# Router logits as f32 products, wider gate and split key products, key scaling on another engine, new orders: one tuned kernel on one core

## The chip, the cores and the metric

One core of a Trainium2 chip runs the whole kernel as one program. The metric is device time in microseconds (us) of that program; lower is better. The engines are TensorE (PE for products, PEld for its weight loads), VectorE (DVE), ScalarE (ACT), GpSimd (POOL) and the queue that issues DMAs (SP). They run side by side and wait for each other with semaphores.

## The reference, cut to what matters

A macaron block on x of shape (4, 512, 128): a mixture-of-experts layer, a gated recurrent attention layer, and the same mixture of experts again, each on a layer norm of x and each added to x.

```
def ffn(x):                                   # 8 experts, top 2
    probs = softmax(x @ Wr.T); topv, topi = top_k(probs, 2)
    combine = sum(topv[..., None] * one_hot(topi, 8), axis=2)
    for e in range(8):
        y_e = gelu(x @ W1[e] + b1[e]) @ W2[e] + b2[e]
        out += combine[..., e, None] * y_e

def attn(x):
    xn = rms_norm(x) * rms_w
    z, x_gate, K, V = split(xn @ in_proj_w + in_proj_b)      # 256, 256, 256 and 32 columns
    x_conv = silu(conv4(x_gate))
    gates = x_conv @ gate_w + gate_b                         # 7 x 16 = 112 columns
    ...                                                      # cbar, sbar, beta and others from the gates
    K = K / (norm(K) + 1e-6); Q = x_conv @ Q_w, normalized in the same way
    for each token:                                          # 16 heads, state S of 2 x 16
        Sd = rotate_and_decay(S); pred = Sd . k
        S = Sd + beta * (v - pred) * k;  retrieved = S . q
    y = group_norm(retrieved @ readout_w) * silu(z) + D_param * x_conv
    return x + y @ out_w

x = x + 0.5 * ffn(layernorm(x))
x = x + attn(layernorm(x))
x = x + 0.5 * ffn(layernorm(x))
```

## The kernel before, in words

The 2048 tokens are worked on as eight tiles of 512. Tiles 0 to 3 belong to the first mixture of experts and to the attention layer: tile n holds tokens 128n to 128n+127 of all four sequences, since the recurrence runs along the sequence. Tiles 4 to 7 are the second mixture of experts, one sequence each, and start only when the attention of all tokens is done, since the group norm needs a whole sequence.

A tile of experts on TensorE is 35 steps `chunk(n, q)`: step q makes 128 hidden columns (`up`, three f32r products of 512 columns, from a high and a low part of x and of W1) and, with a lag of three steps, the output of an earlier block (`down`, four f32 products of 128 columns). ScalarE applies GELU to each block, VectorE multiplies each expert's output with its weight and adds it (`combine`, L1633). Ahead of a tile, VectorE normalizes x (`ffn_norm`), TensorE turns it (`turn`, L1047), ScalarE copies it to SBUF (`turned_x`, tiles 0 to 3 only), VectorE splits it into the two parts (`ffn_split`, L1596 and L1598), and TensorE makes the router's logits from both parts (`route`, through `split_mm`, L1039 to L1041). VectorE finds the two best experts (`router_max`, `router`), and TensorE turns the weights (`weights_T`, L1060) for the bias product `bias2` (L1065).

The attention steps of one tile are laid between the expert steps of the next tiles. On TensorE: `keys` (L1141: a bias product over 64 rows, `two` by `brow`; L1142: the f32 product, 288 columns for K and V), `branch` (L1123), `conv` (L1132), `gates` (L1149: a bias product; L1151: 112 columns), `queries` (L1159), `skip` (L1168), `turned` (L1181), `logs` (L1188), `angles` (L1194), `dots_of` (L1225), `lanes` (L1098), `lanes_of` (L1106), `out_of` (L1234). On GpSimd: `sums` (L476, residual), `keys` (L494, K times its inverse norm) and `scaled` (L501, twice a tile), besides short powers for the norms (L411, L414). On VectorE: `att_head` to `att_inputs` for the gates' arithmetic, `att_bands` (L1740), `att_band`, `att_solve` (L1827, L1829) and the scan itself: 32 blocks of four tokens a tile, four dependent instructions each (L1838 to L1841), in eight `segment`s; then `att_read` (L1856 to L1860), `out_turn` and `out_back`. VectorE's calls stand in one order written out by hand, and so do those of TensorE, ScalarE and GpSimd; two banks of PSUM are handed round in the order of the list PLAN.

SyncE issues all DMAs in its own order: weights, x of the next tile, the gated branch and the residual to HBM and back, the output.

The change touches `route`, `chunk`, `turned_x`, `keys`, `gates`, `turned`, `lanes`, `sums`, `scaled`, `att_loss`, `att_inputs`, `att_band`, `att_read`, `split2` and the four orders.

Of the kernel before, what the change touches and what calls it, by code (L numbers as in the profile page):

```python
# [20 lines left out]
ALU = mybir.AluOpType  # L21
ACT = mybir.ActivationFunctionType
F32 = mybir.dt.float32
# [74 lines left out]
def macaron(nc, x, cols_d, rows_d, const_d, wr_d, w1_d, w2_d, b2_d, win_d, gw_d, qw_d, ro_d, ow_d, out):  # L98
    with ExitStack() as ctx:
# [16 lines left out]
        wrh, wrl = sb("wrh", [P, E], F32R), sb("wrl", [P, E], F32R)  # L116
# [5 lines left out]
        gw = sb("gw", [P, CC, NG * H])  # L122
# [14 lines left out]
        def bias_row(name):  # L137
# [108 lines left out]
        const_ready, bias_ready, wr_split, w1_high, w1_split = (sem(n) for n in ("const_ready", "bias_ready", "wr_split", "w1_high", "w1_split"))  # L246
# [9 lines left out]
        m_full = sem("m_full")  # L256
        FREE = {k: sem("free_" + k) for k in ("turnx", "wT", "g", "z", "gates", "logs", "o", "rT", "retT", "dx", "theta")}
# [5 lines left out]
        zb_load, zs_store, sel_ready, mL_ready, qd0_ready, bp_ready, gk_ready, xk_ready, g_ready, xm_ready, turned_ready = (  # L263
            sem(n) for n in ("zb_load", "zs_store", "sel_ready", "mL_ready", "qd0_ready", "bp_ready", "gk_ready", "xk_ready", "g_ready",
                             "xm_ready", "turned_ready"))
        bands_ready, bands_begun, pq_ready, starts_ready, bu_ready, rms_chain = (sem(n) for n in ("bands_ready", "bands_begun", "pq_ready", "starts_ready", "bu_ready", "rms_chain"))
# [20 lines left out]
            (-1, "turn_q1", "turned"), (-1, "logs", "logs"), (-1, "turn_k0", "turned"), (-1, "turn_k1", "turned"), (-1, "theta", "theta"), (-1, "dots0", "pq"),  # L287
# [59 lines left out]
        def _(sp):  # L347
# [24 lines left out]
            for dst, src in ((gw, gw_d), (qw, qw_d), (ow, ow_d)):  # L372
                sp.dma_start(dst[:], src.rearrange("(c p) n -> p c n", p=P)).then_inc(ld_win, 16)
# [32 lines left out]
        def _(pool):  # L406
# [18 lines left out]
            for e in range(E):  # L425
                if e == 5:
                    x_scale(1)
# [1813 lines left out]
```

## Time and profile before

| | before |
|---|---|
| median of 3 runs (lowest to highest) | 759.36 us (756.79 to 760.47) |
| the profiled execution: its time, its span | 759.25 us, 757.5 us |
| TensorE products busy, share of the span | 681.1 us, 90% |
| VectorE busy | 458.6 us, 61% |
| ScalarE busy | 389.5 us, 51% |
| GpSimd busy | 85.4 us, 11% |

The time of an execution is longer than its span, in which the engines' instructions lie. Products are pipelined, so a row's duration of one product overlaps with the next one's, and the distance between starts tells what it costs. An f32 product shows as two records, an f32r product or a transpose as one. The busy share is a mean over stages with different limits.

### The profile page before, as it was taken

Reading aid. Unit: us, or ns where it says so; the run is one execution under the profiler, and the core shown is the slowest. Engines: PE = TensorE matmul, PEld = TensorE weight load, DVE = VectorE, ACT = ScalarE, POOL = GpSimd, SP = SyncE. Lnnn points to the kernel's source line nnn. Section 1 sums busy time; section 2 is a strip of 40 time slices with the busy share of each in tenths; the row PEclk is TensorE's granted clock in tenths of the full one; section 3 lists DMA queues with packets and bytes.
Section 4 is the critical chain, followed back from the end, with each engine's and each line's share of the span. In section 5 each row is a group of like instructions: output and inputs, shape, how many; then the busy total and the mean of one; then the engine's idle time right before and its main releaser. Section 6 shows DMA issues by size and latency. Waiting matters only on the chain.

```text
span 757.5 us, 11233 instructions
## 1 busy us (share of the span) xinstructions
PE 681.1 (90%) x4022; PEld 544.7 (72%) x4022; DVE 458.6 (61%) x1631; ACT 389.5 (51%) x666; POOL 85.4 (11%) x113
## 2 busy tenths in 40 slices
PE   4999999999999999979793586967999999999997
PEld 3899669877688776877452443234899899999897
DVE  4313226589899898978988998863342434434311
ACT  2544557966569854785654530011543543543542
POOL 2246101210011310020400300001010000000000
PEclk9999899999999999999897698977999999999999
DMA  6120010000000001000000010001000200200000
GB/s 202 57 71 1 1 42 15 1 0 15 29 15 1 1 1 39 5 0 1 1 29 1 17 39 1 0 0 43 1 1 1 56 1 1 56 1 1 15 1 15
DMA packets 17766, 14.76 MB, mean 19 GB/s; under 512 B 1384, under 2 KB 14384, under 8 KB 17712
## 3 DMA queue, kind: packets, MB, share of 16 engines
q1 hardware_dynamic: 17712, 14.05, 6.4%
q8 instruction: 32, 0.52, 0.3%
q14 instruction: 22, 0.18, 0.1%
HBM read 9.86 MB, written 4.19 MB: 19 GB/s over the span
## 4 chain that ended last, share of the span: by engine, by line
PE 38%; DVE 18%; issue 2%; ACT 1%; POOL 1%; DVEq 0%; POOLq 0%; ACTq 0%
PE y_ps L1084 17%; PE h_ps L1039 5%; PE h_ps L1041 4%; PE h_ps L1040 4%; DVE pr L1838 2%; DVE pr L1840 2%; DVE X L1841 2%; DVE cb L1839 2%; DVE prod L1740 1%; PE m_ps L1234 1%; PE m_ps L1132 1%; PE m_ps L1253 1%; DVE qT L1856 1%; PE m_ps L1123 1%; DVE rL L1858 1%
## 5 line engine op out<-in xcount | busy, mean ns | idle before, releaser
L1084 PEld LDWEIGHTS y_ps<-w,hb 128*128 128x128 f32 x2048 | 265.1, 192 | 29.5 <-ACT hb L578 9.4
L1084 PE MATMUL y_ps<-w,hb 128*128 128x128 f32 x2048 | 268.6, 276 | 6.3 <-ACT hb L578 6.2
L578 ACT ACTIVATE hb<-h_ps,cols 128x512 f32<-128x512 f32 x256 | 170.1, 688 | 157.3 <-PE h_ps L1041 156.6
L1039 PE MATMUL h_ps<-xh,w1h 128*128 128x512 f32 x256 | 125.7, 491 | 0.0
L1633 DVE SCALAR_TENSOR_TENSOR acc<-y_ps,comb,acc 128x128 f32<-128x128 f32 x240 | 67.4, 344 | 85.1 <-PE y_ps L1084 84.2
L1040 PE MATMUL h_ps<-xh,w1l 128*128 128x512 f32 x256 | 102.4, 400 | 0.0
L1041 PE MATMUL h_ps<-xl,w1h 128*128 128x512 f32 x256 | 102.3, 400 | 0.0
L547 ACT ACT_TABLE_LOAD x57 | 73.1, 1283 | 1.8 <-PEq L2233 0.8
L1071 PE MATMUL h_ps<-const 128*128 128x512 f32 x82 | 46.9, 695 | 14.1 <-DVE X L1841 10.6
L1041 PEld LDWEIGHTS h_ps<-xl,w1h 128*128 128x128 f32 x256 | 49.3, 192 | 11.8
L1039 PEld LDWEIGHTS h_ps<-xh,w1h 128*128 128x128 f32 x256 | 50.1, 196 | 5.3 <-ACT hb L578 1.7
L1040 PEld LDWEIGHTS h_ps<-xh,w1l 128*128 128x128 f32 x256 | 50.0, 196 | 2.4 <-issue 1.0
L1071 PEld LDWEIGHTS h_ps<-const 128*128 128x128 f32 x82 | 15.3, 212 | 43.0 <-DVE X L1841 27.9
L1838 DVE TENSOR_TENSOR pr<-X,G 128x68 f32<-128x68 f32 x128 | 37.5, 293 | 5.3
L1626 DVE TENSOR_TENSOR acc<-xin,m_ps 128x512 f32<-128x512 f32 x8 | 5.5, 688 | 53.9 <-PE m_ps L1065 53.6
L1840 DVE TENSOR_TENSOR pr<-X,cb 128x80 f32<-128x80 f32 x128 | 33.2, 260 | 4.4
L1841 DVE TENSOR_REDUCE X<-pr 128x16 f32<-128x80 f32 x128 | 30.5, 238 | 4.4
L1839 DVE TENSOR_REDUCE cb<-pr 128x4 f32<-128x68 f32 x128 | 28.7, 224 | 4.4
L1132 PE MATMUL m_ps<-xg,cw 128*128 128x512 f32 x64 | 28.9, 603 | 0.0
L618 ACT ACTIVATE xnT<-X 128x256 f32<-128x256 f32 x8 | 5.4, 674 | 44.5 <-DVEq L1845 44.5
L411 POOL TENSOR_SCALAR rstd<-mv 128x4 f32<-128x4 f32 x12 | 3.2, 266 | 189.6 <-DVE mv L1581 189.6
L411 POOL TENSOR_SCALAR grs<-gvr 128x2 f32<-128x2 f32 x4 | 0.9, 230 | 201.5 <-DVE gvr L1911 201.5
(308 smaller groups left out, 900.1 us busy)
## 6 DMA issues: line engine op xcount, KB each, us to landing
w1s<-in_w SPq DMA_DIRECT2D x8, 256.0 KB, 3.2
gated<-zt SPq DMA_DIRECT2D x4, 512.0 KB, 3.7
gk<-gated SPq DMA_DIRECT2D x4, 512.0 KB, 4.6
xin<-in_x SPq DMA_DIRECT2D x4, 256.0 KB, 2.8
residual<-rs SPq DMA_DIRECT2D x4, 256.0 KB, 2.3
rs<-residual SPq DMA_DIRECT2D x4, 256.0 KB, 4.8
out_x<-xr SPq DMA_DIRECT2D x4, 256.0 KB, 2.4
win<-in_win SPq DMA_DIRECT2D x1, 400.0 KB, 3.3
```

Of the source, the lines that this page charges most:

```text
L547: nc.scalar.preload_act_table_set(name)
L578: nc.scalar.activation(hb[:, q % HBUF, :], hbank(n, q)[:], ACT.Gelu, bias=col("b1", q)).then_inc(gelu_done, 1)
L1039: nc.tensor.matmul(o, wh_, xh_, start=True, stop=False)
L1040: nc.tensor.matmul(o, wl_, xh_, start=False, stop=False)
L1041: return nc.tensor.matmul(o, wh_, xl_, start=False, stop=True)
L1071: nc.tensor.matmul(into[:], ident, const[:].rearrange("p i t -> p (i t)"), start=True, stop=True)
L1084: ins = nc.tensor.matmul(yps[e % YBANKS][:, b * D:(b + 1) * D], hb[:, q % HBUF, b * P:(b + 1) * P], w2[:, e, hc, :], start=(hc == 0 and b ...
L1633: ins = V.scalar_tensor_tensor(dst[:, b, :], yps[e % YBANKS][:, b * D:(b + 1) * D], comb[:, b, e:e + 1], acc[:, b, :], ALU.mult, ALU.add)
L1838: ch.link(V.tensor_tensor(pr1[:], X[:, n, :, BLK].unsqueeze(1).broadcast_to([P, BLK, W1E]), G[:, n], ALU.mult))
L1839: ch.link(V.tensor_reduce(cb[:, n, 0:BLK], pr1[:], AX, ALU.add))
L1840: ch.link(V.tensor_tensor(pr2[:], X[:, n, 0:HD, :], cb[:, n, :].unsqueeze(1).broadcast_to([P, HD, BLK + 1]), ALU.mult))
L1841: ins = V.tensor_reduce(X[:, (n + 1) % NB, 0:HD, BLK], pr2[:], AX, ALU.add)
```

## The change

1. `route` makes the logits in four f32 products a tile, from the turned x in SBUF and the router weights as they are, and no longer waits for the split. The weights' own split goes. In tiles 4 to 7 ScalarE copies the turned x to SBUF (`turned_x2`), and the split reads it there.
2. `gates` is 128 columns wide: 16 columns ahead of each weight block (zeros, or the block before) go with it and are not read.
3. `keys` makes its 288 columns as 256 and 32, each with its own bias product.
4. The keys stay raw. GpSimd's normalized copy goes; the inverse norm goes into beta (`lane3[:, 1]`), into `tail`, and by one more turn on TensorE ("norm") into `att_band`. `att_band` takes the diagonal of q too, which ScalarE copied before.
5. `sums` and `scaled` move from GpSimd to VectorE.
6. New orders on TensorE, ScalarE and VectorE, and in PLAN. GpSimd keeps its powers, the split of W1 and the set-up.

```diff
-            pool.wait_ge(const_ready, 7)
+            nc.gpsimd.memset(gwp[:, 0:H], 0.0).then_inc(const_ready, 1)
+            pool.wait_ge(const_ready, 8)
...
             a_scale(0)
-            sums(0)
             x_scale(2)
-            keys(0)
-            scaled(0, bp, gk, gk_ready, bp_ready)
-            scaled(0, tail, xk, xk_ready, dec_ready)
             a_scale(1)
...
+            def turned_x2(n):
+                act.wait_ge(xT_psum, n - NT + 1)
+                act.wait_ge(lmax_done, n)
+                nc.scalar.activation(xT[:], banks2[0][:], ACT.Copy).then_inc(xT_ready, 1)
...
-                act.wait_ge(pq_ready, NPAIR * (t + 1))
-                nc.scalar.activation(qd[:].rearrange("p n i j -> p n (i j)")[:, :, 0::BLK + 1],
-                                     pq[:, BAT["q0"][0]:BAT["q0"][1]].rearrange("p (n i) -> p n i", i=BLK), ACT.Copy).then_inc(qd0_ready, 1)
+                act.wait_ge(mL_ready, t + 1)
+                job_full(act, "norm", t)
+                nc.scalar.activation(mL[:, 2], bank("norm", t)[:, 0:P], ACT.Copy).then_inc(rk_ready, 1)
...
             def route(o, n):
-                pe.wait_ge(x_split, n + 1)
+                pe.wait_ge(xT_ready, n + 1)
                 for b in range(B):
-                    tok = slice(b * P, (b + 1) * P)
-                    ins = split_mm(o[:, b * E:(b + 1) * E], xh[:, tok], xl[:, tok], wrh[:], wrl[:])
+                    ins = nc.tensor.matmul(o[:, b * E:(b + 1) * E], xT[:, b * P:(b + 1) * P], wr32[:], start=True, stop=True)
...
-                nc.tensor.matmul(o[:, 0:DI + 2 * H], two[:], bias_row("b_kv"), start=True, stop=False)
-                nc.tensor.matmul(o[:, 0:DI + 2 * H], xnT[:, b * P:(b + 1) * P], win[:, 2 * DI:], start=False, stop=True).then_inc(m_full, 1)
+                for a, z in ((0, DI), (DI, DI + 2 * H)):
+                    nc.tensor.matmul(o[:, a:z], two[:], brow[:, a:z], start=True, stop=False)
+                    ins = nc.tensor.matmul(o[:, a:z], xnT[:, b * P:(b + 1) * P], win[:, 2 * DI + a:2 * DI + z], start=False, stop=True)
+                ins.then_inc(m_full, 1)
...
-                    part = o[:, b * NG * H:(b + 1) * NG * H]
-                    nc.tensor.matmul(part, two[:], bias_row("gate_b"), start=True, stop=False)
+                    part = o[:, b * P:(b + 1) * P]
+                    nc.tensor.matmul(part, two[:], brow[:, NBIAS - P:NBIAS], start=True, stop=False)
                     for c in range(CC):
-                        ins = nc.tensor.matmul(part, xc[:, c, b, :], gw[:, c, :], start=False, stop=(c == CC - 1))
+                        ins = nc.tensor.matmul(part, xc[:, c, b, :], gwp[:, c * NG * H:c * NG * H + P], start=False, stop=(c == CC - 1))
...
             route(job("logits", -2), 0).then_inc(m_full, 1)
+            weights_T(job("wT", -2), 0).then_inc(m_full, 1)
             for q in range(0, 3):
-                chunk(0, q)
-            weights_T(job("wT", -2), 0).then_inc(m_full, 1)
-            for q in range(3, 8):
                 chunk(0, q)
             wait_freed(pe, "wT", -2)
             bias2(job("b2", -2)).then_inc(m_full, 1)
...
-            for q in range(0, 3):
-                chunk(1, q)
             route(job("logits", -1), 1).then_inc(m_full, 1)
-            for q in range(3, 6):
+            for q in range(32, 35):
+                chunk(0, q)
+            for q in range(0, 8):
                 chunk(1, q)
             xnorm(-1)
+            chunk(1, 8)
             keys(-1, 0)
...
+            def sums(m):
+
+                dve.wait_ge(xa_ready, B * (m + 1))
+                dve.wait_ge(st_res, 16 * (m + 1))
+                V.tensor_tensor(rs[:], acc[:], xa[:], ALU.add).then_inc(res_ready, 1)
+
+            def scaled(m, by, dst, rdy, wait):
+                dve.wait_ge(kv_ready, B * (m + 1))
+                dve.wait_ge(wait, m + 1)
+                V.tensor_tensor(dst[:, :, 0], kn.rearrange("p b (h d) -> p b h d", d=HD),
+                                        by[:].rearrange("p (b h) -> p b h", b=B).unsqueeze(3).broadcast_to([P, B, H, HD]),
+                                        ALU.mult).then_inc(rdy, 1)
...
+                V.tensor_tensor(bh(bp[:]), lane3[:, 3, :, 0], lane3[:, 1, :, 0], ALU.mult).then_inc(bp_ready, 1)
+                V.tensor_tensor(tail[:], tail[:], ninv[:, 0], ALU.mult).then_inc(tail_ready, 1)
+                chm.add(V.tensor_copy(n2[:].rearrange("p i n -> p (i n)").rearrange("p (b s h) -> p b s h", b=B, s=2),
+                                      bh(ninv[:, 0]).unsqueeze(2).broadcast_to([P, B, 2, H])))
...
+                ch.link(V.tensor_tensor(dn1[:], m4[:, :, 1:], r4[:, :, 0:3], ALU.mult))
+                ch.add(V.tensor_tensor(diag(qq, 0), band("q0"), r4, ALU.mult))
...
             def split2(n):
                 dve.wait_ge(mm1_done, n * (E * HC))
-                dve.wait_ge(xT_psum, n - NT + 1)
-                ffn_split(n, banks2[0][:])
+                dve.wait_ge(xT_ready, n + 1)
+                ffn_split(n, xT[:])
...
+            out_back(2)
             att_read(3, 1)
-            out_back(2)
+            att_back(3)
             out_turn(3)
```

On VectorE `att_norm(n)` now stands ahead of `att_solve(n - 1)`, `att_band(0)` behind the last `combine` of tile 1, the turns of the weights and of the next x at other places among the expert steps; on TensorE the lanes and the second dots of tile 0 stand behind the last step of tile 1, and the logits of tile 3 five steps ahead of the end of tile 2.

## Rows read from the trace of the kernel before

**Rows 1.** Busy time by stage: from:to, length, each engine's busy us, granted clock
```profile
80.00:100.00 20.00, 19.21 (x58) 10.95 (x59) 1.90 (x11) 11.04 (x19) 0.00 (x0) 0.83 0.00 1
163.60:258.50 94.90, 92.17 (x564) 74.96 (x565) 85.31 (x289) 66.15 (x121) 12.17 (x12) 1.00 0.04 12
258.50:359.50 101.00, 94.17 (x553) 73.38 (x552) 88.61 (x320) 67.13 (x123) 10.17 (x9) 0.98 0.03 9
359.50:503.70 144.20, 103.45 (x352) 54.36 (x352) 130.29 (x431) 52.14 (x106) 13.61 (x11) 0.85 0.04 11
529.40:757.50 228.10, 224.03 (x1564) 205.13 (x1564) 78.19 (x300) 103.69 (x150) 6.63 (x12) 0.99 0.05 13
```

**Rows 2.** Waits of VectorE, 240 to 280 and 320 to 360: total, times, longest
```profile
DVE lmax L1603 <- PE m_ps L1041: 1.0, 1, 1.0
...
DVE turns L1761 <- PE m_ps L1195: 2.4, 1, 2.4
```

**Rows 3.** Timeline of TensorE at the router of tile 6: start, length, instruction, count
```profile
582.55 3.73 PE L1084 MATMUL y_ps<-w,hb 128*128 128x128 f32 x32
586.04 0.25 PE L1039 MATMUL m_ps<-wrh,xh 128*128 128x8 f32 x1
...
587.38 0.48 PE L1039 MATMUL h_ps<-xh,w1h 128*128 128x512 f32 x1
```

**Rows 4.** Timeline of TensorE at keys, queries and gates of tile 2
```profile
279.28 0.40 PE L1141 MATMUL m_ps<-brow,two 64*128 64x288 f32 x1
...
280.29 0.39 PE L1141 MATMUL m_ps<-brow,two 64*128 64x288 f32 x1
...
304.89 3.69 PE L1159 MATMUL m_ps<-qw,xc 128*128 128x256 f32 x16 [0.29 <-ACT qT L611]
...
310.10 0.32 PE L1149 MATMUL m_ps<-brow,two 64*128 64x112 f32 x1
...
310.97 0.32 PE L1149 MATMUL m_ps<-brow,two 64*128 64x112 f32 x1
```

**Rows 5.** Timeline of GpSimd and VectorE: blocked instructions and one beside nothing
```profile
177.71 1.29 POOL L476 TENSOR_TENSOR rs<-acc,xa 128x512 f32<-128x512 f32 x1 [9.24 <-DVE xa L1655]
178.11 0.99 DVE L1840 TENSOR_TENSOR pr<-X,cb 128x80 f32<-128x80 f32 x1
...
249.66 1.94 POOL L501 TENSOR_TENSOR xk<-kv,tail 128x1024 f32<-128x1024 f32 x1
...
425.64 1.57 DVE L1838 TENSOR_TENSOR pr<-X,G 128x68 f32<-128x68 f32 x1
427.51 0.24 DVE L1840 TENSOR_TENSOR pr<-X,cb 128x80 f32<-128x80 f32 x1
```

**Rows 6.** VectorE by line: busy us, mean ns of one, idle time before
```profile
L1856 DVE TENSOR_TENSOR qT<-qT,xnT 128x1024 f32<-128x1024 f32 x8 | 9.8, 1220 | 0.1
```

**Rows 7.** Timeline of TensorE at the start
```profile
14.00 0.77 PE L1039 MATMUL h_ps<-xh,w1h 128*128 128x512 f32 x1
...
19.53 0.60 PE L1060 MATMUL m_ps<-const,comb 128*8 128x128 f32 x4 [1.61 <-DVE comb L1622]
...
19.88 0.48 PE L1039 MATMUL h_ps<-xh,w1h 128*128 128x512 f32 x1
```

**Rows 8.** Timeline of TensorE at the first attention steps of tile 0
```profile
79.31 0.66 PE L1113 MATMUL m_ps<-const,xr 128*128 128x128 f32 x4 [0.47 <-ACT xr L625]
80.79 0.37 PE L1141 MATMUL m_ps<-brow,two 64*128 64x288 f32 x1 [0.82 <-issue]
...
86.22 1.04 PE L1039 MATMUL h_ps<-xh,w1h 128*128 128x512 f32 x1
```

**Rows 9.** Timeline at the start of tile 0 (ScalarE) and of tile 4
```profile
9.21 0.60 ACT L570 ACTIVATE xT<-m_ps 128x512 f32<-128x512 f32 x1 [0.65 <-PE m_ps L1047]
...
526.43 0.69 DVE L1596 CAST xh<-m_ps 128x512 fp32r<-128x512 f32 x1 [0.82 <-PE m_ps L1047]
...
529.26 0.61 PE L1039 MATMUL h_ps<-xh,w1h 128*128 128x512 f32 x1
```

More of the change, by code:

```diff
@@ L776, in _ @@
             router(1)
+            for q in range(4, 7):
+                chunk(1, q)
             xnorm(-1)
+            chunk(1, 7)
             keys(-1, 0)
@@ L781, in _ @@
             keys(-1, 3)
[L782 removed]
+            weights_T(-1)
+            for q in range(8, 10):
+                chunk(1, q)
             branch_in(-1)
[L784 to L786 removed]
+            chunk(1, 10)
             table(SILU)
@@ L847, in _ @@
             gate(0)
-            starts(0, 0)
-            lanes_q(0)
-            for q in range(13, 15):
-                chunk(2, q)
-            gates(0)
-            chunk(2, 15)
-            starts(0, 1)
-            queries(0, 0)
-            chunk(2, 16)
-            queries(0, 1)
-            for q in range(17, 19):
+            chunk(2, 7)
+            keys(0, 0)
+            keys(0, 1)
+            queries(0, 0)
+            for q in range(8, 10):
+                chunk(2, q)
+            queries(0, 1)
+            starts(0, 0)
+            chunk(2, 10)
+            keys(0, 2)
+            keys(0, 3)
+            gates(0)
+            for q in range(11, 13):
+                chunk(2, q)
+            turned(0, "q", qTt)
+            for q in range(13, 15):
                 chunk(2, q)
@@ L1290, in _ @@
             queries(-1, 1)
-            chunk(1, 10)
-            gates(-1)
-            skip(-1)
-            for q in range(11, 16):
+            for q in range(15, 18):
                 chunk(1, q)
             turned(-1, "q")
-            for q in range(16, 21):
+            for q in range(18, 20):
+                chunk(1, q)
+            turn(job("turnx", -1), 2).then_inc(m_full, 1)
+            for q in range(20, 23):
+                chunk(1, q)
+            route(job("logits", 0), 2).then_inc(m_full, 1)
@@ L1987, in _ @@
             ffn_split(2, xT[:])
-            att_band(0)
-            job_full(dve, "logits", 0)
-            router_max(2, bank("logits", 0))
-            combine(1, 6)
+            att_back(0)
             combine(1, 7)
@@ L1994, in _ @@
             router(2)
+            att_band(0)
+            att_norm(1)
             att_solve(0)
-            att_norm(1)
             segment(0, 0)
+            segment(0, 1)
+            segment(0, 2)
+            sums(1)
+            segment(0, 3)
             dve.wait_ge(res_ready, 2)
@@ L2030, in _ @@
             ffn_split(3, xT[:])
-            att_angle(1)
-            job_full(dve, "logits", 1)
-            router_max(3, bank("logits", 1))
-            att_bands(1, 1)
-            combine(2, 7)
-            att_inputs(1)
             att_head(2)
-            att_frame(1)
+            att_back(1)
             router(3)
-            out_turn(0)
+            att_norm(2)
             att_band(1)
-            att_norm(2)
-            out_back(0)
+            sums(2)
             att_solve(1)
+            segment(1, 0)
+            segment(1, 1)
+            segment(1, 2)
             dve.wait_ge(res_ready, 3)
@@ L2083, in _ @@
             att_norm(3)
+            sums(3)
+            att_band(2)
             att_solve(2)
```

713 lines of the change are left out of this document (344 added, 369 removed), and 53 rows, old and new, of the table PLAN.

## The prediction

> **What bounds the kernel now.** I read the busy time by stage first [rows 1]. The reader is to see three parts. Up to about 164 us TensorE sets the pace: VectorE is busy 1.9 of the 20 us from 80 to 100. From 163.6, where VectorE adds the last expert of tile 1, to 503.7, where the attention part of the last tile leaves VectorE, VectorE is busy 85.3, 88.6 and 130.3 of 94.9, 101.0 and 144.2 us: 304.2 of 340.1. TensorE has slack there, small before 359.5 (186.3 busy of 195.9 us) and large behind it. From 529.4 on TensorE is the pace again (224.0 of 228.1). So an edit is worth what it takes from TensorE ahead of 164 and behind 504, and from VectorE between. In the middle most of VectorE's idle time is the few tens of ns between short dependent instructions; its waits of over 0.2 us sum to about 8 us, the largest one 2.4 [rows 2].
>
> The sums are made against the profiled execution's own 759.25 us (span 757.5 and 1.75 around it); the median of the runs, 759.36, lies 0.1 above, so I use one for the other.
>
> **Router products.** Twelve f32r products of 8 columns a tile become four in f32. From 586.04 to 587.38 the twelve take 1.34 us, 0.11 each [rows 3]. An f32 product is issued as two records; the 32 records of 128 columns ahead of it start 0.11 apart too (582.55 to 586.04). Eight columns stream faster than 128, so a record's floor is taken to be that 0.11: 8 x 0.11 = 0.89 us, 0.45 saved a tile. Bounds: 0.9 saved if the columns set the time, 0.45 lost if a product takes four such loads (a rival).
>
> **Keys in two pieces.** A batch (one 64-row bias product, then two f32 records) takes 280.29 - 279.28 = 1.01 us at 288 columns; the gates' batch (one 64-row bias product, four records of 0.11) 310.97 - 310.10 = 0.87 [rows 4]. The 256-column records start 0.22 apart (16 in 3.69), so 288 columns cost 0.24 a record. What goes with the 64-row product is then 1.01 - 0.48 = 0.53 at 288 columns and 0.87 - 0.44 = 0.43 at 112, most of it independent of columns: about 0.51 at 256 and 0.38 at 32. After the edit a batch is 0.51 + 2 x 0.22 + 0.38 + 2 x 0.11 = 1.55 us, 0.54 more, 2.1 a tile. Low bound 0.27 a batch (the second bias product costs only a load, 0.11); no gain is possible, since no column goes and three records come. High bound: the group runs at the slow clock, as the first one did (below).
>
> What a 64-row product of 112 columns adds, 0.43 us, is four times a record [rows 4]. The Trainium skill ("TensorE: Matmul & The Clock Gate", Part 3) says that weight loads run beside earlier products just when the row group differs, and that a product of fewer rows takes as long as a full one; by that the 0.43 would be 0.11. The sum goes by the rows; the other way is rival (d).
>
> **Gates 128 wide.** Records of 112 and of 128 columns both step 0.11, so the four records stay and the bias product gains 16 columns: under 0.02 a batch, nothing. Bound: 0.1 a tile.
>
> **Work taken from GpSimd.** A 1024-element product takes GpSimd 1.94 us and a 512-element sum 1.3 or more, and meanwhile VectorE instructions with operands in SBUF wait: one of 80 elements, 0.24 us by itself, takes 0.99 beside the sum, and one of 68 elements takes 1.57 beside the products [rows 5]. From 163.6 to 503.7 I find eight such blocked instructions, the first and the last shown, which lose 9.2 us together. That time comes back. The price: the two key products at 1.22 each, as another one of 1024 elements [rows 6], the sum at the 0.69 of 512 elements [rows 9], and four small ones (tail times the inverse norm, its copy into n2, two more in att_band) at 0.2 each, a little under that of 80 elements, 0.8: 3.9 a tile, 11.7 for tiles 1 to 3. Tile 0's share lies ahead of 163.6, in idle VectorE time; without that cover it costs 3.9. The sum now waits on VectorE, with the expert sums behind it, for the store of the residual of the tile before, which is issued a whole tile earlier: nothing, or up to 2 us where it is late. Net +2.5. Bounds: 3.4 a tile if the small ones overlap, 5 if the strided outputs of the products slow them: +1 to +6. No kn product is left, so the turns of the keys need no inverse norm; where VectorE is the pace that changes no sum.
>
> **The start.** Weights for tile 0 are now turned before any expert product. Before, three expert products ran first, TensorE waited 1.61 us for the turn at 19.53, and the fourth began at 19.88 [rows 7]. The router no longer waits for the split of x and starts some 1.6 us earlier with 8 records instead of 12, so the turn comes about 2.4 us earlier, at 17.1. Behind it come 0.4 for the turn, three expert products (2.1 at full clock; 3.9 as measured there, 14.00 to 17.92, where the wait began) and bias2 (1.3, which before came later). Equal work is done at 19.6 to 21.4 against 19.88: -0.3 to +1.5. TensorE idles some 5 us ahead of it, so the slow end is the nearer: +1.0.
>
> **Tile 0's attention.** At 79.31 and 80.79 TensorE waits 0.47 and 0.82 [rows 8], and in these 20 us the granted clock averages 0.83 [rows 1], 3.4 us lost. The new order has the expert products 6 and 7 ahead of the turn of x and 8 behind it: both waits are covered (-1.3), and I take half of the clock's loss back (-1.7; bounds 0 and -3.4).
>
> **Stage sums.** To 163.6, TensorE's pace: start +1.0, keys +2.1, waits and clock -3.0, two router groups -0.9. The lanes and the second dots of tile 0 move behind tile 1's experts (-2.5 of TensorE), and att_band moves behind them on VectorE (+2.4); these cancel. Sum -0.8, bounds -5 to +3. From 163.6 to 503.7, VectorE's pace: +2.5 for the work. Its idle time changes with the orders: the wait for logits (1.0) goes, since the router no longer needs the split, and of the wait for theta (2.4) I take half [rows 2]; -2.0, bounds -6 and +8. The keys of tiles 1 and 2 (+2.1 each) are covered by TensorE's 9.6 us of slack before 359.5; without that cover they cost 4.2. Tile 3's keys lie where TensorE is idle for a quarter of the time.
>
> Behind 503.7: at tile 4 the split began at 526.43 and the first expert product at 529.26, with the router's products between [rows 9]. Now ScalarE copies x to SBUF first (0.60, as at 9.21), two instructions of 0.69 split it, and the router runs beside them: 2.1 instead of 2.83, -0.7. Tiles 5 to 7 save 0.45 each, -1.35. ScalarE's copy (0.60 a tile) is hidden: ScalarE is busy under half of this stage (103.7 of 228.1); without that cover it costs 0.6 to 1 a tile. It waits for the turned x, with the next GELU queued behind it; the output product that needs that GELU comes three expert products later, so up to 3 us of waiting there cost nothing. att_back(3) and out_back(2) move into waits: -0.3. Sum -2.35.
>
> Total: 759.25 - 0.8 + 2.5 - 2.0 - 2.35 = **756.6 us**.
>
> **Rivals.** (a) The orders close VectorE's waits (-6 instead of -2) and the clock holds through the first keys (-1.7 more): 750.9. For it: the two largest waits, for logits and for theta, are for steps that stand earlier in TensorE's new order. Against: only 8 us are there, and with TensorE at 95% before 359.5 an order that closes one wait there can open another. (b) The second 64-row product makes the keys so sparse that the granted clock falls in them in tiles 0 to 2, and TensorE becomes the bound before 359.5. The first group shows the price: its four batches took 5.4 us (80.79 to 86.22) instead of 4.0 [rows 8]; by that ratio 6.2 become 8.3. Nothing comes back in tile 0 (+1.7), tiles 1 and 2 pay 2.1 each, and their 4.2 of keys are no longer covered: 756.6 + 1.7 + 4.2 + 4.2 = 767. It decides once TensorE's additions pass its 9.6 us of slack. Against it: the gates' batches are about half waiting too, and the other stages before 359.5 hold the clock at 0.98 or more [rows 1]. (c) The router edit doesn't do what it says, and an f32 product of 8 columns takes four loads: 16 x 0.11 = 1.79 us a tile, 0.45 lost instead of saved, at five places on the path: 756.6 + 4.5 = 761. Against it: 16 f32 products of the expert output are 32 records [rows 3], two each. (d) A 64-row product costs no more than its own record: 0.13 at 256 columns, 0.11 at 32. A batch is then 0.13 + 0.44 + 0.11 + 0.22 = 0.90 us, 0.11 less than now, tile 0's keys save 0.4 instead of costing 2.1: 754.1. Against it: the 0.43 above.
>
> The Trainium skill ("FP8 and Floating Point Precision", TensorE Precision Notes) has the rule behind (c): true FP32 takes four passes through the array.
>
> **How the numbers follow.** Likeliest case 0.50 (own range 752 to 762), (a) 0.25, (b) 0.18, (c) 0.05, (d) 0.02. A measurement of this kernel tells 0.5%, 3.8 us, from no change: below 755.6 is faster, over 763.2 slower. Faster: all of (a) and (d) and 0.16 of the likeliest, 0.43. Slower: (b) and 0.02 of the rest, 0.20. Within: 0.37. The range 748 to 766 takes in (a), (c), the bounds of the likeliest and the edge of (b).
>
> **What would show it.** Router groups of eight records over 0.9 us; key batches 1.5 us apart in four groups with granted clock near 1.00; no GpSimd instruction of 1.9 us and no VectorE short instruction over its usual time; two VectorE products of about 1.2 us a tile; the last out_turn near 503 to 505; tile 4's first expert product 2.1 us behind the copy's start and back tiles 0.45 shorter. Wrong would be: waits of VectorE for TensorE of several us between 164 and 360 (rival b), clock below 0.9 at the keys, a ScalarE wait ahead of out_proj or the split in the back tiles, or key products well over 1.3 us.

## The result and the profile after

The changed kernel takes 765.27 us (median; 761.2 to 769.22), the kernel before 758.19 beside it: a ratio of 1.0098, 95% interval 1.006 to 1.0136. It is slower by 1%, and the forecast was 756.6, faster by 0.4%. The profiled execution of the changed kernel is one of its longer ones, 769.18 with a span of 767.4 at a mean granted clock of 0.938; its shortest, 761.20 and 761.52, have 0.950 and 0.953. The sums below are made against that execution.

| | before | after |
|---|---|---|
| start to the last expert sum of tile 1 | 163.58 | 161.36 |
| from there to the last out_turn | 340.1 | 354.2 |
| behind it, to the end of the span | 253.7 | 251.8 |

So the loss lies in the middle part: 14.1 us, against a gain of 2.2 ahead of it and 1.9 behind. First the busy time by stage, with the columns of [rows 1]: stretch, its length, then busy us and instructions of TensorE, its weight loads, VectorE, ScalarE and GpSimd, the granted clock, DMA. The middle three stretches begin and end at the same instructions as in [rows 1]; 80 to 100 is the same time and not the same work, and the last stretch begins 1.2 ahead of tile 4's first expert product, where in [rows 1] it begins with it.

```profile
80.00:100.00 20.00, 20.00 (x92) 14.81 (x92) 3.57 (x18) 10.32 (x23) 0.00 (x0) 0.83 0.00 1
161.40:266.10 104.70, 99.82 (x591) 79.72 (x591) 91.18 (x325) 72.42 (x131) 4.20 (x8) 0.97 0.04 11
266.10:367.80 101.70, 98.19 (x550) 75.71 (x550) 86.98 (x302) 64.52 (x117) 2.98 (x6) 0.95 0.03 9
367.80:515.50 147.70, 110.41 (x378) 61.39 (x377) 130.43 (x447) 53.15 (x108) 3.47 (x6) 0.82 0.04 11
540.10:767.40 227.30, 223.03 (x1560) 203.63 (x1560) 78.13 (x302) 106.31 (x154) 6.62 (x12) 1.00 0.05 13
```

VectorE's busy time in the middle is 308.6 us against 304.2, about as forecast; its idle time is 45.5 against 35.9; some 6.3 of these 9.6 us lie before 367.8 and 3.4 behind. What changed most is TensorE between 161.4 and 367.8: 198.0 busy us against 186.3, and a clock of 0.97 and 0.95 where it had been 1.00 and 0.98. The timeline of TensorE at the keys of tiles 0, 1 and 2 (from 84, 197 and 297) shows where (start, length, instruction, shapes, count):

```profile
84.66 0.38 PE L1121 MATMUL m_ps<-brow,two 64*128 64x256 f32 x1
...
86.15 0.38 PE L1121 MATMUL m_ps<-brow,two 64*128 64x256 f32 x1
...
197.41 0.35 PE L1121 MATMUL m_ps<-brow,two 64*128 64x256 f32 x1 [1.19 <-DVE acc L1604]
...
297.37 0.38 PE L1121 MATMUL m_ps<-brow,two 64*128 64x256 f32 x1
297.69 0.70 PE L1122 MATMUL m_ps<-win,xnT 128*128 128x256 f32 x2
298.31 0.28 PE L1121 MATMUL m_ps<-brow,two 64*128 64x32 f32 x1
298.52 0.41 PE L1122 MATMUL m_ps<-win,xnT 128*128 128x32 f32 x2
...
300.67 1.18 PE L1122 MATMUL m_ps<-win,xnT 128*128 128x256 f32 x2
...
305.09 0.77 PE L1017 MATMUL h_ps<-xh,w1h 128*128 128x512 f32 x1
```

A batch takes 86.15 - 84.66 = 1.49 us. In tile 2 two records of 256 columns take 0.70 at 297.69 and 1.18 at 300.67, and the expert record at 305.09 takes 0.77 where one at full clock takes 0.48 (638.54, below): the clock fell in the third of four batches, and expert products pay for it too. In tile 0 it fell in the fourth. In tile 1 only two batches stand together, and TensorE waits 1.19 us between them, at 197.41, for a sum of VectorE; the clock falls in the second. The granted clock of these stretches, one for the keys of each of the tiles 0 to 2 (last but two columns):

```profile
89.00:95.00 6.00, 6.00 (x21) 4.60 (x21) 0.00 (x0) 1.37 (x4) 0.00 (x0) 0.51 0.00 0
199.00:206.00 7.00, 7.00 (x24) 6.02 (x24) 6.14 (x26) 1.08 (x3) 0.00 (x0) 0.56 0.36 106
301.00:311.00 10.00, 10.00 (x33) 7.76 (x33) 8.68 (x36) 1.52 (x5) 0.00 (x0) 0.50 0.01 2
```

These stretches lie mostly at the lower of the two levels, 1.2 of 2.4 GHz, and each begins inside a keys group. VectorE then waits for what TensorE delivers late. Its waits between 161.4 and 266.1 (two lines) and between 266.1 and 367.8 (total, times, longest):

```profile
DVE rs L1659 <- PE m_ps L1149: 2.5, 1, 2.5
DVE acc L1611 <- PE y_ps L1061: 1.7, 1, 1.7
...
DVE acc L1611 <- PE y_ps L1061: 3.8, 2, 3.6
DVE turns L1758 <- PE m_ps L1176: 1.1, 1, 1.1
```

### The profile page after: what moved, and what is told of

Same layout as the page of the kernel before. It is cut to its first block, busy times and chain, and to the rows that moved or that the text cites. A ratio compares the mean times of both kernels' runs of the same rounds, so it can differ in the third digit from the quotient of the medians.

```text
span 767.4 us, 11296 instructions
## 1 busy us (share of the span) xinstructions
PE 696.8 (91%) x4042; PEld 557.3 (73%) x4042; DVE 459.9 (60%) x1657; ACT 393.4 (51%) x671; POOL 53.2 (7%) x98
## 4 chain that ended last, share of the span: by engine, by line
PE 71%; DVE 21%; ACT 4%; issue 2%; POOL 1%; DMA 0%; DVEq 0%; ACTq 0%; POOLq 0%; SPq 0%
PE y_ps L1061 28%; PE h_ps L1017 8%; PE h_ps L1018 7%; PE h_ps L1019 7%; DVE pr L1836 2%; PE m_ps L1122 2%; PE m_ps L1140 2%; DVE pr L1838 2%; DVE X L1839 2%; DVE cb L1837 2%; PE m_ps L1111 2%; DVE G L1827 2%; DVE prod L1825 2%; PE m_ps L1084 1%; PE m_ps L1207 1%
## 5 line engine op out<-in xcount | busy, mean ns | idle before, releaser
L1061 PEld LDWEIGHTS y_ps<-w,hb 128*128 128x128 f32 x2048 | 267.9, 193 | 23.7 <-ACT hb L553 1.7
L1048 PEld LDWEIGHTS h_ps<-const 128*128 128x128 f32 x82 | 16.9, 221 | 38.0 <-DVE X L1839 19.1
L1836 DVE TENSOR_TENSOR pr<-X,G 128x68 f32<-128x68 f32 x128 | 35.2, 275 | 5.5
L1838 DVE TENSOR_TENSOR pr<-X,cb 128x80 f32<-128x80 f32 x128 | 31.0, 242 | 4.4
L1111 PEld LDWEIGHTS m_ps<-xg,cw 128*128 128x128 f32 x64 | 11.7, 188 | 15.0 <-issue 14.8
```

Of the source, the lines that this page charges most:

```text
L1048: nc.tensor.matmul(into[:], ident, const[:].rearrange("p i t -> p (i t)"), start=True, stop=True)
L1061: ins = nc.tensor.matmul(yps[e % YBANKS][:, b * D:(b + 1) * D], hb[:, q % HBUF, b * P:(b + 1) * P], w2[:, e, hc, :], start=(hc == 0 and b ...
L1111: ins = nc.tensor.matmul(o[:].rearrange("p (b t) -> p b t", b=B), cw[:, c * KS + j], xg[:, c, :, j:j + P], start=(j == 0), stop=(j == KS - 1))
L1836: ch.link(V.tensor_tensor(pr1[:], X[:, n, :, BLK].unsqueeze(1).broadcast_to([P, BLK, W1E]), G[:, n], ALU.mult))
L1838: ch.link(V.tensor_tensor(pr2[:], X[:, n, 0:HD, :], cb[:, n, :].unsqueeze(1).broadcast_to([P, HD, BLK + 1]), ALU.mult))
```

## The experiments

Theory K: the split of the keys is the cause, since its second 64-row product makes the group long and half waiting, so that TensorE's clock falls. Rival O: the new orders are the cause. Rival V: VectorE's added products are. Each run stands against the kernel before, run beside it (759.2 to 759.3 us).

**Keys in one piece, on the changed kernel.**

```
-                for a, z in ((0, DI), (DI, DI + 2 * H)):
+                for a, z in ((0, DI + 2 * H),):
```

> The changed kernel with the keys of a batch again as one piece of 288 columns (one bias product, two records), all else as changed. Theory K (the keys' split is the cause): a batch falls from 1.49 to about 1.01 us, the granted clock stays near 1.00 through the groups of tiles 1 and 2 where it fell to 0.50 behind 199 and 300 us, and the wait of VectorE for TensorE between 164 and 360 shrinks: 765.3 less 1.9 for tile 0, less about 3 to 4 each for tiles 1 and 2 as far as VectorE's pace allows: 754 to 758. Rival O (the new orders are the cause, the keys only lie beside them): only tile 0's 1.9 comes back and the waits of VectorE stay: 762 to 764. Rival V (VectorE's added products are the cause): as O.

749.6 us (749.16 to 751.82), ratio 0.9879 (0.9856 to 0.9902): 15.7 under the changed kernel and faster than the one before. By stage, cut at the same instructions, and the first batches of tile 0:

```profile
80.00:100.00 20.00, 20.00 (x89) 12.68 (x89) 3.19 (x15) 11.05 (x23) 0.00 (x0) 1.00 0.00 1
155.90:255.80 99.90, 94.55 (x580) 75.51 (x579) 91.12 (x326) 72.40 (x131) 4.20 (x8) 1.00 0.04 12
255.80:351.40 95.60, 91.73 (x538) 70.47 (x539) 86.81 (x302) 64.56 (x117) 2.98 (x6) 1.00 0.03 9
351.40:497.70 146.30, 107.66 (x373) 58.19 (x371) 130.50 (x447) 53.60 (x109) 3.47 (x6) 0.84 0.04 11
```

```profile
84.21 0.39 PE L1121 MATMUL m_ps<-brow,two 64*128 64x288 f32 x1
...
85.21 0.40 PE L1121 MATMUL m_ps<-brow,two 64*128 64x288 f32 x1
```

That is more than K's 754 to 758. The clock is 1.00 in every stage to 351, tile 0's included, and a batch takes 1.0. Between the two profiled executions (769.18 and 749.76) the split costs 5.0 us in the stage of tile 1's experts, 4.8 and 6.2 in those of tiles 2 and 3, 1.4 and 1.5 in the two behind, and 0.5 lies ahead of all keys. VectorE's busy time is that of the changed kernel to 0.2 us, while its idle time falls from 45.5 to 33.4. Neither orders nor VectorE's products were touched, so O and V are out as causes by themselves; in tile 1 the new order has a part in it, as the next run shows.

**Keys in two pieces, on the kernel before.** The edit of the diff's keys alone.

> The kernel before with the keys of a batch as 256 and 32 columns, nothing else changed. Theory K: batches of 1.49 us, TensorE's slack before 359.5 (9.6 us) is used up by 1.9 a tile and by clock lost behind the groups: 763 to 769. Rival O: the old orders carry the longer groups under their slack, only tile 0 pays its 1.9 to 3.8: 760 to 762. Rival V: as O.

772.94 us, ratio 1.018 (1.0157 to 1.0204), 13.6 slower, more than K expected. The first batch of tile 0's keys and the expert product behind the fourth, then the stages of the experts of tiles 2 and 3 and the one behind:

```profile
84.12 0.35 PE L1142 MATMUL m_ps<-brow,two 64*128 64x256 f32 x1 [0.82 <-issue]
...
92.69 0.77 PE L1039 MATMUL h_ps<-xh,w1h 128*128 128x512 f32 x1
```

```profile
170.30:265.40 95.10, 93.55 (x576) 76.66 (x577) 85.39 (x289) 66.23 (x121) 12.15 (x12) 1.00 0.04 12
265.40:370.20 104.80, 99.00 (x565) 77.32 (x564) 88.62 (x319) 67.00 (x123) 10.16 (x9) 0.95 0.03 8
370.20:520.20 150.00, 111.16 (x371) 60.40 (x371) 130.49 (x431) 52.53 (x107) 13.68 (x11) 0.81 0.04 11
```

Ahead of the last expert sum of tile 1 the profiled execution loses 6.7 us (170.3 against 163.6). Of these 3.3 lie ahead of the first keys (84.12 against 80.79 in [rows 8]), where the edit changes nothing: the first turn of x already begins at 10.19 instead of 8.09. That part is not the split's. The keys of tile 0 then take 92.69 - 84.12 = 8.57 us instead of 86.22 - 80.79 = 5.43 [rows 8]: 3.1 more, where four batches at full clock would be 1.9 more. In the stage behind, the longer keys (1.9 us) are hidden, as the forecast said: 95.1 against 94.9, at a clock of 1.00. In the old order TensorE doesn't wait between the batches of tile 1, split or whole; so the split alone does not make the changed kernel's 4.8 us there. The new order has a part in them, and at these batches it differs by its wait. In the next stage the four split batches of tile 2 follow one another without a wait, the clock is 0.95 instead of 0.98, and 3.8 us are lost; the last loses 5.8 (0.81 instead of 0.85). Here, too, the loss comes with the clock, and where no clock is lost the slack holds.

**Both bias products first, and one bias product for two pieces.** What of the split is it? The first of these keeps its six records a batch and the columns, and takes away one switch from 64 to 128 rows and back. (Both bias products start before either sum goes on, so its keys are not the reference's; the work issued is the same.) The second has one bias product of 288 columns ahead of two pieces.

```
-                for a, z in ((0, DI), (DI, DI + 2 * H)):
-                    nc.tensor.matmul(o[:, a:z], two[:], brow[:, a:z], start=True, stop=False)
+                for a, z in pieces:
+                    nc.tensor.matmul(o[:, a:z], two[:], brow[:, a:z], start=True, ...)
+                for a, z in pieces:
                     ins = nc.tensor.matmul(o[:, a:z], xnT[...], win[...], start=False, stop=True)
```

```
+                nc.tensor.matmul(o[:, 0:DI + 2 * H], two[:], bias_row("b_kv"), start=True, stop=False, ...)
                 for a, z in ((0, DI), (DI, DI + 2 * H)):
-                    nc.tensor.matmul(o[:, a:z], two[:], brow[:, a:z], start=True, stop=False)
                     ins = nc.tensor.matmul(o[:, a:z], xnT[...], win[...], start=False, stop=True, ...)
```

> The changed kernel with both 64-row bias products of a batch first and both 128-row products behind them: the same products and columns, half the switches between 64 and 128 rows. Theory K with the switches as the cost of the second piece: a batch falls to about 1.2 us, the clock holds for longer, 758 to 763. If the added records themselves are the cost, a batch stays at 1.4 to 1.5 and the time at 764 to 767. Rivals O and V: 764 to 766, since only tile 0 would show the shorter group.

> The changed kernel with one 64-row bias product of 288 columns for a batch and the 128-row products still in two pieces of 256 and 32 columns: five records a batch where the split has six. If the second 64-row product, with its switch between 64 and 128 rows and back, is what the split costs (K): batch about 1.1 us, clock near 1.00 through the groups before 350, time 750 to 753. If more records in a group are enough: batch 1.3 or more, clock falls again, 758 to 766.

751.97 us (0.9924, 0.9899 to 0.9949) and 752.34 (0.9918, 0.9892 to 0.9944). The first is under the 758 to 763 expected of it, and its batch is shorter than the 1.2 expected. The batches follow each other at 1.09 and 1.10:

```profile
84.48 0.40 PE L1122 MATMUL m_ps<-brow,two 64*128 64x256 f32 x2
84.80 0.84 PE L1124 MATMUL m_ps<-win,xnT 128*128 128x256 f32 x4
85.57 0.40 PE L1122 MATMUL m_ps<-brow,two 64*128 64x256 f32 x2
```

```profile
84.44 0.39 PE L1120 MATMUL m_ps<-brow,two 64*128 64x288 f32 x1
84.77 0.84 PE L1122 MATMUL m_ps<-win,xnT 128*128 128x256 f32 x4
85.54 0.39 PE L1120 MATMUL m_ps<-brow,two 64*128 64x288 f32 x1
```

The two more 128-row records cost 0.1 us a batch, and the second 64-row product nothing more when it follows the first (1.09 with two, 1.10 with one). So the price of the second piece, 1.49 - 1.01 = 0.48, is nearly all the additional switch from 64 to 128 rows and back (1.49 - 1.09 = 0.40). Without it the clock stays at 1.00 before 350 in both profiled executions (750.43 and 751.92); of the others, four of nine and one of five took 756.1 to 757.0, and where they lose it is not known.

**Keys split, batches spread.** The changed kernel's products, with expert products from around the group laid between the batches, in TensorE's and ScalarE's order (here TensorE's at tile 2):

```
             keys(1, 0)
+            chunk(3, 9)
             keys(1, 1)
+            chunk(3, 10)
             keys(1, 2)
+            chunk(3, 11)
             keys(1, 3)
```

> The changed kernel, keys still split, but an expert product (one up, one down) between the batches of tiles 1 and 2 and around those of tile 0, both in TensorE's and in ScalarE's order; the number of expert products does not change. If the clock falls because some 6 us of half-waiting products follow one another (K, by length of the group): the clock holds near 1.00 before 350, only the longer batches and some added entries (0.3 each) stay: 755 to 760. If the count of such products is what matters, however they lie: the clock falls as before, 764 to 769.

756.78 us (0.9985, 0.9963 to 1.0007), 8.5 under the changed kernel with the same products. By stage:

```profile
80.00:100.00 20.00, 19.55 (x98) 13.35 (x97) 3.61 (x18) 10.98 (x23) 0.00 (x0) 1.00 0.00 1
159.30:259.80 100.50, 96.82 (x593) 77.18 (x592) 91.10 (x325) 72.60 (x131) 4.20 (x8) 1.00 0.04 12
259.80:357.50 97.70, 93.99 (x549) 72.16 (x549) 86.86 (x301) 64.36 (x117) 2.98 (x6) 1.00 0.03 9
```

The clock is 1.00 throughout, with all of the split's records and switches in place. For tiles 0 and 2 that shows that the clock falls because the batches follow one another, not because of their number. In tile 1 the edit takes away the wait between the batches too (an expert step fills it), so there the two are not told apart. The profiled execution, 754.38, is one of the shortest (754.22 to 762.24). Its span is 4.6 us over that of the whole keys: 2.9 in the stage of tile 1's experts, of which the longer batches are 1.9, 0.5 and 2.3 in the next two, 0.5 at the start, and 1.6 less behind. The medians differ by 7.2; where the longer executions lose the rest is not known.

**Work back on GpSimd.** The sum and the two key products on GpSimd again, first with the keys split, then with whole keys, and then the sum alone with whole keys.

```
-                V.tensor_tensor(rs[:], acc[:], xa[:], ALU.add).then_inc(res_ready, 1)
+                nc.gpsimd.tensor_tensor(rs[:], acc[:], xa[:], ALU.add).then_inc(res_ready, 1)
...
-                V.tensor_tensor(dst[:, :, 0], ...)
+                nc.gpsimd.tensor_tensor(dst[:, :, 0], ...)
```

> The changed kernel with the sum for the residual and the two key products of a tile on GpSimd again (still from the raw keys, keys still split). Theory K: where TensorE is the bound VectorE's work costs nothing either way, and elsewhere the move was worth little: 763 to 767, with VectorE instructions blocked beside the GpSimd ones again. Rival V (VectorE's added products are what made the kernel slower): 757 to 761. If the relief of VectorE was worth what the old trace's blocked instructions say (9.2 us lost against 11.7 added), 763 to 765.

> Keys in one piece as in the first run, and the sum for the residual and the two key products on GpSimd again. By the forecast's term (VectorE's work grows by 11.7 and its blocked time falls by 9.2): 2.5 faster, 747. By what the run with split keys and GpSimd showed (VectorE's busy time equal, some 6 us more of waiting behind 368 us): 754 to 757.

> Keys in one piece, and only the sum for the residual on GpSimd; the two key products stay on VectorE. The run with all three on GpSimd took 756.7. If the sum blocks VectorE and holds up the chain as the products do: about a third of the 7 us, 752. If the products alone, which the next step waits for, make the loss: 749 to 750.5.

772.26 us (1.0182, 1.0151 to 1.0212), 756.68 (0.9971, 0.9952 to 0.999) and 751.57 (0.9894, 0.9879 to 0.991). So the move to VectorE is worth 7.0 us with split keys and 7.1 with whole ones; the first run lies over everything expected of it. What the forecast has for this move alone is a cost of 0.2: three tiles of 2 x 1.22 + 0.69, 9.4, less the 9.2 of blocked time. The other 2.3 of its 2.5 are the small products for the inverse norm, which stay on VectorE in all three runs, so the 747 expected of the second run took off too much. The stages of the second run, one of its products on GpSimd with the instruction of VectorE that waits for it, and the same products on VectorE in the changed kernel (busy us, mean ns):

```profile
156.40:260.10 103.70, 97.41 (x580) 77.62 (x578) 91.54 (x323) 72.31 (x131) 11.16 (x11) 0.97 0.04 11
260.10:356.10 96.00, 91.78 (x538) 70.61 (x539) 86.66 (x300) 64.68 (x117) 6.21 (x8) 1.00 0.03 9
356.10:505.90 149.80, 104.67 (x373) 56.70 (x371) 130.96 (x443) 53.88 (x109) 10.12 (x10) 0.84 0.04 11
```

```profile
361.71 1.93 POOL L496 TENSOR_TENSOR gk<-kv,bp 128x1024 f32<-128x1024 f32 x1 [0.24 <-POOL rms L414]
...
370.32 1.86 DVE L1837 TENSOR_TENSOR prod<-G,dots 128x1632 f32<-128x1632 f32 x1 [1.88 <-ACT G L597]
```

```profile
L1631 DVE TENSOR_TENSOR xk<-kv,tail 128x1024 f32<-128x1024 f32 x4 | 4.9, 1224 | 0.1
L1631 DVE TENSOR_TENSOR gk<-kv,bp 128x1024 f32<-128x1024 f32 x4 | 4.9, 1219 | 0.0
...
L1626 DVE TENSOR_TENSOR rs<-acc,xa 128x512 f32<-128x512 f32 x4 | 2.8, 691 | 0.1
```

VectorE is busy 309.2 us in the middle with the work on GpSimd and 308.4 with the work on VectorE: what it took over and what it no longer loses to blocking are equal. The time differs by waiting. A product takes 1.93 on GpSimd and 1.22 on VectorE. The last stage takes 149.8 instead of 146.3, and one wait there hangs on GpSimd: the product gk of tile 2 begins at 361.71, behind GpSimd's powers for the norms; ScalarE's copy of it and TensorE's lanes follow; and VectorE waits 1.9 for their result at 370.32, where it waits 0.2 with the products its own. The rest of the 3.5 is not traced. The two products at 428 and 430 hold nothing up: ScalarE takes the first only at 442.46. The sum alone costs 2.0, but in that run, as in the one with all three, the clock in the stage of tile 2's experts is 0.97. TensorE's wait between the first two batches of tile 1 is 2.05 and 2.01 in these two, and 1.68 with whole keys and no GpSimd work. The dip stands in three runs without GpSimd work too (below), so whether the sum makes it is open.

**The old start, on whole keys.**

```
             route(job("logits", -2), 0).then_inc(m_full, 1)
-            weights_T(job("wT", -2), 0).then_inc(m_full, 1)
             for q in range(0, 3):
                 chunk(0, q)
+            weights_T(job("wT", -2), 0).then_inc(m_full, 1)
...
```

> Keys in one piece, and the old order at the start: three expert products ahead of the turn of tile 0's weights, the bias product five expert products later. By the forecast's term (+1.0 for the new order; the ninth expert product began 0.98 later in the changed kernel): 748.6. If the early start of the records at a low clock decides instead, no difference: 749.6.

748.46 us (748.22 to 748.83), ratio 0.9862 (0.9842 to 0.9881): 1.1 less, as the term says. The first stage is 0.6 shorter in this run's profile and 2.0 in that of the next run, which has the same start.

**Gates with one bias product, on the old start and whole keys.**

```
+                nc.tensor.matmul(o[:].rearrange("p (b n) -> p b n", b=B), two[:],
+                                 brow[:, NBIAS - P:NBIAS].unsqueeze(1).broadcast_to([64, B, P]), start=True, ...)
                 for b in range(B):
                     part = o[:, b * P:(b + 1) * P]
-                    nc.tensor.matmul(part, two[:], brow[:, NBIAS - P:NBIAS], start=True, stop=False)
```

> Keys in one piece, the old order at the start, and the gates' four 64-row bias products of 128 columns as one of 512: one switch between 64 and 128 rows a tile instead of four, the same columns. If a switch costs what the keys' runs show (0.2 to 0.3 us each): 0.7 to 0.9 us less of TensorE in each gates group, half of it where TensorE is the pace (tile 0), the clock no lower anywhere: 747 to 748.5 against 748.5 for the same kernel with four bias products. If the switches are hidden in the gates: 748.5.

747.46 us (745.11 to 750.21), ratio 0.9845 (0.9822 to 0.9867). It is the lowest median of all runs, but the interval overlaps that of the run before it, so the 1.0 is not shown as time. In the profile the gates of tile 0 last

```profile
104.76 0.49 PE L1130 MATMUL m_ps<-brow,two 64*128 64x512 f32 x1
...
107.07 1.95 PE L1152 MATMUL m_ps<-dow,xc 128*128 128x128 f32 x16
```

107.07 - 104.76 = 2.31 us, against 3.49 (106.20 to 109.69) in the run with four bias products: 1.18 less for three switches, 0.39 each, as in the keys. Both kernels beat the kernel before and the changed one.

**Router products twice, on whole keys.**

```
+                    for _ in range(2):
                         ins = nc.tensor.matmul(o[:, b * E:(b + 1) * E], xT[...], wr32[:], start=True, stop=True)
```

> Keys in one piece, each of the router's four f32 products issued twice into the same place: 8 records of 0.11 us more a tile. If the router's records cost what the forecast says, 0.11 each, wherever TensorE is the pace (tiles 0 and 2's router ahead of the end of tile 1, and tiles 4 to 7, some six groups of 0.89): 749.6 plus 4 to 5.5, 754 to 755. If they lie beside other work: 750.

761.13 us (759.31 to 763.14): 11.5 more, twice what was expected. The sixteen records of tile 0 and of tile 6:

```profile
9.94 3.58 PE L1032 MATMUL m_ps<-wr,xT 128*128 128x8 f32 x16 [0.73 <-ACTq L540]
...
626.21 1.85 PE L1032 MATMUL m_ps<-wr,xT 128*128 128x8 f32 x16
627.91 0.48 PE L1017 MATMUL h_ps<-xh,w1h 128*128 128x512 f32 x1
```

At full clock they take 627.91 - 626.21 = 1.70, 0.11 each, as forecast. In the profiled execution, whose span is 9.6 longer, 3.3 us of it lie in the second mixture (four groups of 0.9), 3.2 ahead of the last expert sum of tile 0 (its first group runs at half clock, 0.21 a record), 0.9 in the stage of tile 1's experts, and 2.4 in the stage of tile 2's experts, at a clock of 0.98 instead of 1.00. I had left out the doubled price of the first group and such a dip.

**Gates 112 columns wide, on whole keys.**

```
-                    part = o[:, b * P:(b + 1) * P]
-                    nc.tensor.matmul(part, two[:], brow[:, NBIAS - P:NBIAS], start=True, stop=False)
+                    part = o[:, b * NG * H:(b + 1) * NG * H]
+                    nc.tensor.matmul(part, two[:], bias_row("gate_b"), start=True, stop=False)
...
```

> Keys in one piece, and the gates 112 columns wide as in the kernel before. By the forecast (records of 112 and of 128 columns both step 0.11): no difference, 749.6. If the narrower records load the switches differently: up to 0.4 a tile either way, 748 to 751.

749.64 us (0.9876, 0.986 to 0.9892) against 749.6: no difference.

## Why the prediction was wrong

**The failed step** is a cover: "The keys of tiles 1 and 2 (+2.1 each) are covered by TensorE's 9.6 us of slack before 359.5", and with it, in tile 0, "I take half of the clock's loss back". I priced the split by records at full clock. At full clock it is 1.49 a batch and 1.9 a tile, a little less than the 1.55 and 2.1 of the forecast. What I left to rival (b) was that the group then pulls the clock down, in it and for the expert products behind it. In the profiled execution TensorE gains 11.7 busy us between 161.4 and 367.8, past the 9.6 from which (b) was to decide. Roughly 3.8 are the longer keys, 2.5 the moved lanes and dots, 6.2 clock (0.03 x 104.7 + 0.05 x 101.7, less the 2.0 of before). VectorE's idle time, forecast at -2.0, came out at +9.6. That is 11.6 of the 12.6 us between 756.6 and this execution's 769.2; the median lies 8.7 over the forecast.

The cover failed in two more places. In tile 1 the slack would have covered the longer batches alone, as the old order shows (95.1 against 94.9); the new order puts a wait of 1.19 us between them, and the forecast named such a wait in a word against rival (a) and priced none. And of VectorE's 9.6 us 3.4 lie behind 367.8, where the prediction has tile 3's keys "where TensorE is idle for a quarter of the time". As a mean of the stage that holds (110.4 busy of 147.7), but from 400 to 420, around these keys, TensorE is busy 19.0 of 20 us, and the clock falls in their fourth batch too. With whole keys 1.4 of this stage comes back.

**Rival (b)** was the case that came: 767 forecast, 765.27 measured. Its size was right partly by luck: I priced a fall inside the groups alone, while 301 to 311 shows that over half of the low stretch lies on expert products; other steps gained more than forecast, and tile 1 paid by another way. The two reasons that I gave against (b) did not bear on it. The gates' batches are about half waiting, as I said, but four of them last 3.4 us (310.10 to 313.43 in the kernel before), the four split batches 6.0; the spread run shows that it is the succession that counts. And that the other stages held the clock was a reading of one-piece keys. The first group of tile 0 in [rows 8] was the sign to follow: there the clock fell around one-piece keys with two waits ahead of them; with the waits covered it holds through whole keys and falls inside split ones.

The Trainium skill ("TensorE: Matmul & The Clock Gate", Part 1, on a second failure mode) describes a kernel whose TensorE idles briefly between groups of products often enough for its clock to swing between both levels. The trace agrees in the swing between two levels, and in tile 1, where TensorE idles 1.19 us between two batches. In tiles 0 and 2 it differs: the clock is 0.50 from 301 to 311 with TensorE never idle by its busy time (10.00 of 10.00).

**Rival (d)**, by which a product of fewer rows costs no more than its record, is refuted between products of 128 rows, where a second one added 0.40 a batch; behind another of 64 rows it added nothing that shows (1.09 against 1.10).

**Without the split**, the other steps can be read in the run with whole keys, whose forecast by my terms is 756.6 - 2.1 = 754.5, or 752.8 with all of tile 0's clock; it took 749.6.

- First part: 163.6 - 0.8, less the 2.5 of lanes and dots that move behind it, is 160.3; it ends at 161.36 with split keys and at 155.92 with whole ones.
- Start: +1.0 forecast; the old order gives 1.1 back by the medians.
- Tile 0's attention: the two waits are covered and the clock is 1.00 from 80 to 100, so all 3.4 come back instead of 1.7. With split keys none did: 0.83.
- Router: 0.81 us a group from 637.73 to 638.54 in the changed kernel, 0.53 saved against a forecast of 0.45; rival (c) is out.

```profile
637.73 0.96 PE L1031 MATMUL m_ps<-wr,xT 128*128 128x8 f32 x8
638.54 0.48 PE L1017 MATMUL h_ps<-xh,w1h 128*128 128x512 f32 x1
```

- Gates: nothing, as forecast.
- VectorE's work in the middle: 308.4 against 304.2; less the 2.4 of att_band that moved in, +1.8 against +2.5. The products took the 1.22 and the sum the 0.69 forecast. The blocked time was sized right too: the runs with GpSimd show equal busy time. But the term counted busy time alone. The move is worth 7.1 us all the same, in part by a chain that no longer runs through GpSimd (1.9 us of waiting against 0.2); that gain I had at nothing.
- VectorE's idle time: 33.4 with whole keys against 35.9, -2.5 against -2.0 forecast. The waits for logits and theta went from 1.0 and 2.4 to none and 0.6, as its waits between 155.9 and 255.8, and 255.8 and 351.4, show:

```profile
DVE corr L1748 <- ACT phi L679: 0.4, 1, 0.4
...
DVE turns L1758 <- PE m_ps L1176: 0.6, 1, 0.6
```

- Behind the last out_turn: -1.9 in the changed kernel and -3.4 with whole keys, against -2.35. At tile 4 the copy began at 539.38 and the first expert product came at 541.29, 1.9 later where 2.1 was forecast and 2.83 was before. Yet from the last out_turn to that product it takes 25.8 us against 25.5, at a granted clock of 0.66 against 0.76, and the products of tiles 4 to 7 save 2.1 (226.1 against 228.2) and not 1.35, so the sum is nearer the forecast than its parts:

```profile
539.38 0.60 ACT L545 ACTIVATE xT<-m_ps 128x512 f32<-128x512 f32 x1 [10.48 <-PE m_ps L1025]
...
541.29 0.50 PE L1017 MATMUL h_ps<-xh,w1h 128*128 128x512 f32 x1 [0.20 <-DVE xl L1574]
```

Left open: what makes the clock fall in the stage of tile 2's experts. There the first two batches of tile 1's keys stand together. In the three profiles where they follow without a wait or with expert products between them (the kernel before, its keys split, the batches spread) the clock is 1.00. In the new order TensorE waits between them for a bias sum of VectorE. With split keys the clock falls behind waits of 1.19 and 1.53. With whole keys it is 1.00 at 1.68 and 1.70 (whole keys alone, gates at 112), falls to 0.97 or 0.98 at 1.66 to 1.70 in three others (the two with the old start, the router doubled) and at 2.01 and 2.05 (GpSimd work), and with one switch a batch it is 1.00 at 1.59 and 1.61. So the wait stands ahead of each such fall but doesn't decide it alone; the new order without it, with the keys in one piece, was not tried.

## What to carry to other kernels

A group whose main products fill less than half of its time (0.66 of 1.49 us a batch here) can have two prices: its own length, and the clock that it takes from the dense products behind it. Count each switch from 64 to 128 rows and back (0.4 us here), make one small product of several where the sums allow it, and where a group must be long, lay dense products between its parts. Look in a new order for waits inside such a group. Slack read at full clock is no cover for a part that can lower the clock.

## What the runs showed of the hardware

- Two products of the same 64 rows in a row took no longer than one of their columns together (1.09 and 1.10 us a batch); with 128-row products between them a batch took 0.40 more, and in the gates each such switch 0.39.
- TensorE, busy for 10.00 of 10.00 us by its records, ran at a granted clock of 0.50 from 301 to 311 in the changed kernel; 5.9 us of these are expert products of 128 rows behind the keys.
- VectorE's busy time was the same to 0.8 of 309 us whether it did two products and a sum a tile or GpSimd did them beside it.
